# Attention stage of a graph network: raw turned x with centred weights, scores of the neighbours by way of DRAM, and a small setup

## The chip, the cores and the metric

The kernel runs on all 8 cores of one Trainium2 chip. Each core does the attention and the state-space layer for all 16 batches, and the last two layers only for its own 64 of the 512 nodes. The metric is the device time in microseconds of the slowest core. The engines are TensorE (PE in the profile; its weight loads are PEld), VectorE (DVE), ScalarE (ACT), GpSimd (POOL) and SyncE (SP), which issues most of the DMAs.

## The reference, cut to what matters

Four layers follow one another, each added to x. The change touches the first, a graph attention over a normalized x, and small constants of the later ones:

```python
h  = layernorm(x)                          # (16, 512, 128), over the last axis
Wh = h @ W                                 # W: (128, 128)
s1, s2 = Wh @ a1, Wh @ a2                  # one number per node
e  = leaky_relu(s1[:, :, None] + s2[:, None, :], 0.2)
e  = where(adj == 0, -inf, e)              # adj: (512, 512), the same for all batches
x  = x + softmax(e, axis=-1) @ Wh          # layer 1
h2 = layernorm(x)                          # goes into the Mamba-2 block
```

## The kernel before, in words

A batch is 512 nodes by 128 features, held as four tiles of 128 nodes (T = 4) with the nodes on the partitions. `setup` loads the adjacency matrix, the node identity of the core (`own`), all of x and the weights. It makes the scaled Laplacian L, the mask NEGM (0 or -1e30), the weights of the attention with a column for s1 (WEXT, 129 wide) and a 128-wide copy of the s2 weights (WA2B), the statistics of the first six batches, the folded output weights WF, and the first power of L on the core's own columns. All engines meet at the end of the block, and SyncE belongs to it with its queue of loads.

`attention` is one block in which every engine has its order of work written out by hand, with semaphores between them. The loop variable b counts batches, and each engine's pass b holds parts of several batches:

- GpSimd normalizes x (`norm`, L398), and raises variances to the power -0.5 (`x_rstd`, `make_rstd`).
- TensorE turns the normalized tiles (`transposes`, L552), ScalarE copies them to SBUF (`keep_ht`). `project` (L559, L564) then gives s2 spread over all partitions, 128 x 512 in one PSUM bank, and Wh with s1. Both are made three batches ahead.
- VectorE adds the mask to s2 and takes the maximum of each row (`mask`, L432), two batches ahead. ScalarE applies the leaky ReLU with s1 as bias (`leaky`) and the exponential with its sum (`exp`).
- TensorE turns the probabilities (`turn`, L572), four 128 x 128 blocks for each of the four tiles, into two PSUM banks. They are copied to SBUF (`evacuate`, L669 and L452): tile 1 by VectorE, tiles 0, 2 and 3 by ScalarE. `mix` (L581) multiplies them by Wh.
- VectorE divides, adds x (`update`, L463), takes the statistics of the result (`stats`, `means`, `keep`) and normalizes it (`norm2`, L502) for the next layer. TensorE turns that (`transposes2`, L593), ScalarE copies it (`keep_ht2`), TensorE makes the time steps of the Mamba block (`step_products`, L599), and VectorE adds a bias (`keep_dt`, L507), which frees the bank.
- In batches 4, 5, 7, 8, 10 and 11 TensorE makes half of a further power of L on the own columns (`own_rows`, L609), in half of the bank of the turned tiles.

The order on VectorE in pass b is: evacuate(b, 1), keep_dt(b-3), keep_wh(b+2), mask(b+2) four times, update(b-1), tops(b+2), x_stats(b+5), norm2(b-2), stats, means and keep(b-1). That on TensorE is: turn(b, 0), turn(b, 1), step_products(b-3), own_rows, mix(b, 0), turn(b, 2), mix(b, 1), transposes(b+3), turn(b, 3), mix(b, 2), project(b+3), transposes2(b-2), mix(b, 3).

## Time and profile before

| | us |
|---|---|
| median of 3 runs | 702.73 |
| lowest and highest run | 702.27 and 745.86 |
| the profiled execution | 705.0 |
| span of its slowest core (6) | 703.3 |
| spans of all cores | 693.0 to 703.3 |
| core 6, busy: PE, PEld, DVE, ACT, POOL | 617.8, 530.4, 543.8, 460.9, 408.2 |
| setup, attention, the rest, on core 6 | 0 to 26, 26 to 212, 212 to 703 |

The profile is of one execution and of its slowest core. The span runs from the first to the last instruction; the execution's own time has a little around it. In the time order, instructions of the same line that follow one another are one row with their count, and lengths overlap, as engines take the next instruction before the last one is out: differences of starts are the cost, not the lengths. An fp32 product shows as two instructions. What is in brackets is the idle time of the engine ahead of the row and what ended it.

### The profile page before, as it was taken

Reading aid. Unit: us, or ns where it says so; the run is one execution under the profiler, and the core shown is the slowest. Engines: PE = TensorE matmul, PEld = TensorE weight load, DVE = VectorE, ACT = ScalarE, POOL = GpSimd, SP = SyncE. Lnnn points to the kernel's source line nnn. Section 1 sums busy time; section 2 is a strip of 40 time slices with the busy share of each in tenths; the row PEclk is TensorE's granted clock in tenths of the full one; section 3 lists DMA queues with packets and bytes.
Section 4 is the critical chain, followed back from the end, with each engine's and each line's share of the span. In section 5 each row is a group of like instructions: output and inputs, shape, how many; then the busy total and the mean of one; then the engine's idle time right before and its main releaser. Section 6 shows DMA issues by size and latency. Waiting matters only on the chain. (4 is left out here: it accounts for less than half of the span.)

```text
span 703.3 us, 13818 instructions; the slowest of 8 cores (693.0 to 703.3 us)
## 1 busy us (share of the span) xinstructions
PE 617.8 (88%) x3959; PEld 530.4 (75%) x3959; DVE 543.8 (77%) x1561; ACT 460.9 (66%) x944; POOL 408.2 (58%) x574
## 2 busy tenths in 40 slices
PE   3579999999976989999999999999987979987884
PEld 3368998989864778888888888888874567875562
DVE  5338979777757678999999999999964667724896
ACT  1188887878827678888888888888842223405572
POOL 3622554451331378888888998888895452401452
PEclk9989999999976699999999999999995989998898
DMA  7720000000000000000000000000000000000001
GB/s 193 188 73 1 1 1 2 1 1 1 1 1 24 5 9 11 11 11 10 11 12 10 11 12 10 12 11 11 9 1 0 1 0 2 1 0 1 1 1 30
DMA packets 21290, 12.24 MB, mean 17 GB/s; under 512 B 5048, under 2 KB 19360, under 8 KB 21216
## 3 DMA queue, kind: packets, MB, share of 16 engines
q1 hardware_dynamic: 19584, 11.10, 6.3%
q8 instruction: 33, 0.54, 0.3%
q10 hardware_dynamic: 1632, 0.27, 0.2%
q14 instruction: 41, 0.34, 0.2%
HBM read 8.47 MB, written 0.79 MB: 13 GB/s over the span
## 5 line engine op out<-in xcount | busy, mean ns | idle before, releaser
L1235 DVE SCALAR_TENSOR_TENSOR mb_conv<-mb_b_proj,conv_w,mb_conv 128x511 f32<-128x511 f32 (+1 forms) x141 | 104.2, 743 | 7.2 <-ACT mb_conv L1028 4.6
L581 PE MATMUL gat_b_o<-gat_wh,gat_probs_t 128*128 128x128 f32 x512 | 72.1, 285 | 4.8 <-ACT gat_probs_t L669 4.3
L922 PEld LDWEIGHTS mb_b_y<-mb_xdt,mb_seg_exp 128*128 128x128 f32 x512 | 68.8, 195 | 3.6
L1187 POOL TENSOR_TENSOR mb_y_gated<-mb_y,mb_z 128x256 f32<-128x256 f32 x64 | 51.7, 808 | 33.7 <-DVE mb_y L1285 32.7
L581 PEld LDWEIGHTS gat_b_o<-gat_wh,gat_probs_t 128*128 128x128 f32 x512 | 65.4, 200 | 6.2 <-ACT gat_probs_t L669 6.1
L922 PE MATMUL mb_b_y<-mb_xdt,mb_seg_exp 128*128 128x64 f32 x512 | 65.4, 272 | 0.0
L1247 DVE TENSOR_TENSOR mb_seg_exp<-mb_seg_exp,mb_xh 128x512 f32<-128x512 f32 x64 | 56.2, 879 | 5.9 <-ACT mb_seg_exp L1061 5.9
L1168 POOL TENSOR_TENSOR mb_xdt<-mb_xh,dt 128x256 f32<-128x256 f32 x64 | 40.6, 634 | 24.6 <-ACT mb_xh L1073 17.3
L1061 ACT ACTIVATE mb_seg_exp<-mb_b_seg 128x512 f32<-128x512 f32 x64 | 38.3, 598 | 18.4 <-PE mb_b_seg L887 17.5
L1170 POOL TENSOR_TENSOR mb_xd<-mb_xh,d_wide 128x256 f32<-128x256 f32 x64 | 48.0, 751 | 0.0
L654 ACT ACTIVATE gat_leaky<-gat_masked,gat_wh 128x512 f32<-128x512 f32 x64 | 45.5, 716 | 2.1
L1750 ACT ACTIVATE ode_z_turned<-ode_b_z 128x512 f32<-128x512 f32 x16 | 9.6, 597 | 56.1 <-PE ode_b_z L91 56.1
L937 PE MATMUL mb_b_yt<-mamba_w_out_lin,mb_yt 128*128 128x128 f32 x256 | 43.9, 296 | 2.6 <-ACT mb_yt L1078 2.6
L663 ACT ACTIVATE gat_probs<-gat_leaky,gat_exp_bias 128x512 f32<-128x512 f32 x64 | 45.5, 714 | 0.0
L1169 POOL TENSOR_TENSOR mb_xw<-mb_xh,dt_decay_out 128x256 f32<-128x256 f32 x64 | 45.3, 708 | 0.0
L1835 POOL TENSOR_TENSOR ex_hw<-ex_r,router_wide 128x512 f32<-128x512 f32 x16 | 24.8, 1551 | 35.2 <-ACT ex_r L1947 21.2
L432 DVE CUSTOM_DVE_ANT_0 gat_masked<-gat_b_s,neg_mask 128x512 f32<-128x512 f32 x64 | 40.2, 684 | 5.2 <-PE gat_b_s L559 5.2
L1078 ACT ACTIVATE mb_yt<-mb_b_yt 128x256 f32<-128x256 f32 x64 | 24.1, 376 | 27.9 <-PE mb_b_yt L931 27.9
L390 POOL TENSOR_TENSOR rstd<-rstd,minus_half 128x4 f32<-128x4 f32 x10 | 10.5, 1046 | 53.1 <-DVE rstd L476 53.1
L405 POOL TENSOR_TENSOR X<-X,b_lin_wide 128x512 f32<-128x512 f32 x16 | 20.3, 1270 | 35.1 <-DVE mamba_h L502 33.9
L937 PEld LDWEIGHTS mb_b_yt<-mamba_w_out_lin,mb_yt 128*128 128x128 f32 x256 | 36.4, 200 | 5.3 <-ACT mb_yt L1078 4.1
L1194 POOL TENSOR_TENSOR mb_rms<-mb_rms,minus_half 128x1 f32<-128x1 f32 x64 | 38.1, 595 | 3.8 <-ACT mb_square L1087 3.6
(333 smaller groups left out, 1988.4 us busy)
## 6 DMA issues: line engine op xcount, KB each, us to landing
X<-in_x SPq DMA_DIRECT2D x16, 256.0 KB, 6.3
mb_ct<-mb_xbc SPq DMA_DIRECT2D x16, 128.0 KB, 2.2
seg_rows_in<-cum_rows SPq DMA_DIRECT2D x128, 2.0 KB
adj<-in_adj SPq DMA_DIRECT2D x4, 256.0 KB, 4.8
w<-in_L_ffn_W SPq DMA_DIRECT2D x2, 512.0 KB
seg_rows_in<-cum_rows SPq DMA_DIRECT2D x64, 4.0 KB
w<-in_L_ffn_Wo SPq DMA_DIRECT2D x1, 512.0 KB
out<-ex_out SPq DMA_DIRECT2D x2, 256.0 KB, 2.4
```

What stands on the lines that cost most here:

```text
L432: dve.tensor_tensor_reduce(ZM[u][:, t, :], b_s2[:, :], m.NEGM[:, t, :], 1.0, 3 * NEG, ALU.add, ALU.max, TOP[u][:, t:t + 1]).then_inc(S("ma ...
L581: mm = pe.matmul(b_o[u][:, t * P:(t + 1) * P], PT[t % 2][:, s, :], WH[b % RING][:, s, 0:128], start=(s == 0), stop=(s == T - 1))
L654: act.activation(V[:, t, :], ZM[u][:, t, :], ACT.Prelu, bias=WH[b % RING][:, t, 128:129], alpha=LEAK)\
L663: act.activation(PS[u][:, t, :], V[:, t, :], ACT.Exp, bias=BIAS[u][:, 1, t:t + 1], accum_out=SUM[b % RING][:, t:t + 1]).then_inc(S("exped" ...
L922: mm = pe.matmul(bank[:, HD * h:HD * h + HD], ES[q % 4][:, h, :], XDT[q % 2][:, HD * h:HD * h + HD], start=True, stop=True)
L937: mm = pe.matmul(b_yt[:, 256:384], YT[q % 2][:, g, :], m.WF[:, g, :], start=(g == 0), stop=(g == 1))
L1168: pool.tensor_tensor(heads(XDT[k][:, :]), xh, over_heads(m.DTS, q), ALU.mult).then_inc(S("x_scaled"), 1)
L1169: pool.tensor_tensor(heads(XW[k][:, :]), xh, over_heads(m.DD, q), ALU.mult).then_inc(S("x_scaled"), 1)
L1170: pool.tensor_tensor(heads(XD[q % 3][:, :]), xh, m.DH[:, :].unsqueeze(2).broadcast_to([P, HEADS, HD]), ALU.mult).then_inc(S("x_scaled"), 1)
L1187: pool.tensor_tensor(YG[q % 2][:, 0:INNER], Y[q % 2][:, :], ZS[b % 2][:, c, :], ALU.mult).then_inc(S("y_ready"), 1)
L1235: op = dve.scalar_tensor_tensor(out=dst, in0=bank_of(b, k)[:, 0:N - back], scalar=m.CW[:, g, 3 - back:4 - back], in1=dst, op0=ALU.mult, op ...
L1247: dve.tensor_tensor(es, es, XH[q % 3][:, 320:448].unsqueeze(1).broadcast_to([P, HEADS, P]), ALU.mult).then_inc(S("m_ready"), 1)
```

## The change

The host now gives x twice: `x_rows` with the four tiles of a batch side by side in rows of 2 KB, and `x_turned`, the raw x with features on the partitions. The weights are centred instead of x: W minus its column means. So TensorE multiplies raw turned x by centred weights, and the factor 1/std of each node is applied when Wh is copied out of PSUM (`keep_wh`, a product with a broadcast column on VectorE, two scaled copies on ScalarE). `norm`, `transposes` and `keep_ht` are gone.

WEXT gets a 130th column, s2, in place of the 512-wide product. Per batch SyncE stores that column to DRAM as one row of 512 numbers (`s2_rows`), waits for it, and loads the row into all 128 partitions (S2, two buffers). `mask` reads S2.

Setup keeps the small products of the attention weights and the first loads; adj is loaded straight into NEGM. L, its diagonal, the mask, WF, the statistics of the first batches and the first own power are made in the attention block, and own_rows has eight halves, in batches 1, 2, 4, 5, 7, 8, 10 and 11, in a bank of its own. The remaining loads are issued by SyncE between the scores of the batches.

`project(b+3)` moves on TensorE from ahead of transposes2 to behind turn(b, 1). ScalarE makes all four evacuations of a batch. `means` writes to MV directly, without the copy of L96.

```diff
+def load_x(sp, m, IN, b):
+    sp.dma_start(m.X[:, b * N:(b + 1) * N], IN["x_rows"][b]).then_inc(m.x_loaded[b // 2], 16)
+
+
+def load_xt(sp, m, IN, b):
+    sp.dma_start(m.XT[b % 4][:, :], IN["x_turned"][b]).then_inc(m.xt_loaded[b % 4], 16)
...
             def _(sp):
+                load_xt(sp, m, IN, 0)
+                load_x(sp, m, IN, 0)
+                load_x(sp, m, IN, 1)
+                load_xt(sp, m, IN, 1)
                 for t in range(T):
-                    sp.dma_start(ADJ[:, t, :], IN["adj"][t * P:(t + 1) * P, :]).then_inc(S(f"adj_loaded{t}"), 16)
...
-                    load_x(b)
-
-                for dst, src in ((m.WIN[:, :], IN["L0_ffn_W_in"]), (m.DTB[:, :], wide(IN["L0_ffn_dt_bias"], 4)),
-                                 (m.BLIN[:, :], wide(IN["L0_ffn_b_lin"], 128)), (m.AH[:, :], wide(IN["L0_ffn_A_log"], 4))):
-                    sp.dma_start(dst, src).then_inc(S("soon_loaded"), 16)
...
+                pe.wait_ge(S("weights_loaded"), 16 * 2)
+                pe.transpose(b_turn[:, 0:128], W0[:, :], m.IDENT[:, :]).then_inc(S("turned"), 1)
+                pe.wait_ge(S("turned_copied"), 1)
+                pe.matmul(b_small[:, 0:2], WT[:, :], A12[:, :], start=True, stop=True).then_inc(S("small_products"), 1)
+                pe.wait_ge(S("w_raw"), 2)
+                pe.matmul(b_small[:, 256:386], m.ONES[:, :], WRAW[:, :], start=True, stop=True).then_inc(S("w_sums"), 1)
...
+                def s2_rows(b):
+                    sp.wait_ge(S("wh_ready0"), b + 1)
+                    sp.wait_ge(S("wh_ready1"), b + 1)
+                    sp.dma_start(m.s2[b].rearrange("(t p) -> p t", p=P), WH[b % RING][:, :, 129]).then_inc(S("s2_stored"), 16)
+                    sp.wait_ge(S("s2_stored"), 16 * (b + 1))
+                    wait(sp, S("masked"), (b - 1) * T)
+                    sp.dma_start(S2[b % 2][:, :], wide(m.s2[b], N)).then_inc(S(f"s2_loaded{b % 2}"), 16)
+
+                load_xt(sp, m, IN, 3)
+                sp.dma_start(m.RT[:, :, 0, :], IN["own"].rearrange("(t p) f -> p t f", p=P)).then_inc(S("own_loaded"), 16)
+                later = later_loads(m, IN)
+                n = 0
+                for b in range(B):
+                    s2_rows(b)
+                    if b == 0:
+                        for dst, src in ((m.WIN[:, :], IN["L0_ffn_W_in"]), (m.DTB[:, :], wide(IN["L0_ffn_dt_bias"], 4)),
+                                         (m.BLIN[:, :], wide(IN["L0_ffn_b_lin"], 128)), (m.AH[:, :], wide(IN["L0_ffn_A_log"], 4))):
+                            sp.dma_start(dst, src).then_inc(S("soon_loaded"), 16)
+                    if b + 4 < B:
+                        load_x(sp, m, IN, b + 4)
+                        load_xt(sp, m, IN, b + 4)
+                    while b and n < len(later) and n < 3 * b:
+                        dst, src = later[n]
+                        sp.dma_start(dst, src).then_inc(m.later_loaded, 16)
+                        n += 1
+                sp.wait_ge(m.later_loaded, 16 * len(later))
...
                 def keep_wh(b):
                     dve.wait_ge(S("wh_product"), b + 1)
+                    dve.wait_ge(S("x_rstd"), b + 1)
                     wait(dve, S("mixed"), (b - RING + 1) * T)
-                    dve.tensor_copy(WH[b % RING][:, 0:2, :], b_wh[0][:, 0:260].rearrange("p (t n) -> p t n", t=2)[:, :, 0:129])\
+                    dve.tensor_tensor(WH[b % RING][:, 0:2, :], b_wh[0][:, 0:260].rearrange("p (t n) -> p t n", t=2),
+                                      m.RSTD[:, b * T:b * T + 2].unsqueeze(2).broadcast_to([P, 2, 130]), ALU.mult)\
                        .then_inc(S("wh_ready0"), 1)
 
                 def mask(b, ts):
                     u = b % 2
-                    dve.wait_ge(S("s2_ready"), b + 1)
+                    dve.wait_ge(S(f"s2_loaded{u}"), 16 * (b // 2 + 1))
                     for t in ts:
                         wait(dve, S("leaky_made"), (b - 2) * T + t + 1)
-                        dve.tensor_tensor_reduce(ZM[u][:, t, :], b_s2[:, :], m.NEGM[:, t, :], 1.0, 3 * NEG, ALU.add,
+                        dve.tensor_tensor_reduce(ZM[u][:, t, :], S2[u][:, :], m.NEGM[:, t, :], 1.0, 3 * NEG, ALU.add,
                                                  ALU.max, TOP[u][:, t:t + 1]).then_inc(S("masked"), 1)
 
                 def tops(b):
...
+
+                x_stats(0)
+                x_stats(1)
+                keep_wh(0)
+                for t in range(T):
+                    laplacian(t)
+                keep_wh(1)
+                no_edges()
+                for t in range(T):
+                    diagonal(t)
+                dve.wait_ge(S("mask_known"), 1)
+                mask(0, range(T))
+                tops(0)
+                x_stats(2)
+                keep_wh(2)
+                mask(1, range(T))
+                tops(1)
+                out_weights()
+                x_stats(3)
+                x_stats(4)
+                dve.wait_ge(S("soon_loaded"), 16 * 4)
                 dve.tensor_copy(DTB16[:, :].rearrange("p (t h) -> p t h", t=T),
-                                m.DTB[:, :].unsqueeze(1).broadcast_to([P, T, HEADS]))
-                for b in range(2):
-                    mask(b, range(T))
-                    keep_wh(b)
-                    tops(b)
+                                m.DTB[:, :].unsqueeze(1).broadcast_to([P, T, HEADS])).then_inc(S("dt_bias"), 1)
                 for b in range(B + 3):
-                    if b < B:
-                        evacuate(b, 1)
+                    if b == 3:
+                        dve.wait_ge(S("dt_bias"), 1)
                     if 3 <= b < B:
...
                 def project(b):
-                    u = b % 2
-                    pe.wait_ge(S("ht_ready"), b + 1)
-                    wait(pe, S("masked"), b * T)
-                    pe.matmul(b_s2[:, :], m.WA2B[:, :], HTS[u][:, :], start=True, stop=True).then_inc(S("s2_ready"), 1)
+                    pe.wait_ge(m.xt_loaded[b % 4], 16 * (b // 4 + 1))
                     wait(pe, S("wh_ready0"), b)
                     wait(pe, S("wh_ready1"), b)
                     for t in range(T):
                         at = 130 * (t % 2)
-                        mm = pe.matmul(b_wh[t // 2][:, at:at + 129], HTS[u][:, t * P:(t + 1) * P], m.WEXT[:, :],
+                        mm = pe.matmul(b_wh[t // 2][:, at:at + 130], m.XT[b % 4][:, t * P:(t + 1) * P], m.WEXT[:, :],
                                        start=True, stop=True)
                     mm.then_inc(S("wh_product"), 1)
...
+                project(0)
+                project(1)
+                pe.wait_ge(m.out_w_loaded, 16 * 3)
+                for g in range(2):
+                    mm = pe.transpose(b_own[:, 128 * g:128 * g + 128], m.WO[:, g, :], m.IDENT[:, :])
+                mm.then_inc(S("wo_turned"), 1)
+                project(2)
+                pe.wait_ge(S("wo_copied"), 1)
+                for g in range(2):
+                    mm = pe.matmul(b_own[:, 256 + 128 * g:384 + 128 * g], WOT[:, 128 * g:128 * g + 128], m.WL[:, :],
+                                   start=True, stop=True)
+                mm.then_inc(S("wf_product"), 1)
                 for b in range(B + 3):
                     if b < B:
                         turn(b, 0)
                         turn(b, 1)
+                    if b + 3 < B:
+                        project(b + 3)
                     if 3 <= b:
                         step_products(b - 3)
                     if b in OWN_HALVES:
-                        pe.wait_ge(S("dt_raw"), b - 2)
                         own_rows(OWN_HALVES[b])
                     if b < B:
                         mix(b, 0)
                         turn(b, 2)
                         mix(b, 1)
-                    if b + 3 < B:
-                        transposes(b + 3)
-                    if b < B:
                         turn(b, 3)
                         mix(b, 2)
-                    if b + 3 < B:
-                        project(b + 3)
                     if 2 <= b <= B + 1:
...
                 def keep_wh(b):
                     act.wait_ge(S("wh_product"), b + 1)
+                    act.wait_ge(S("x_rstd"), b + 1)
                     wait(act, S("mixed"), (b - RING + 1) * T)
-                    act.activation(WH[b % RING][:, 2:4, :], b_wh[1][:, 0:260].rearrange("p (t n) -> p t n", t=2)[:, :, 0:129], ACT.Copy)\
-                       .then_inc(S("wh_ready1"), 1)
+                    for t in (2, 3):
+                        q, at = b * T + t, 130 * (t - 2)
+                        mm = act.activation(WH[b % RING][:, t, :], b_wh[1][:, at:at + 130], ACT.Identity, scale=m.RSTD[:, q:q + 1])
+                    mm.then_inc(S("wh_ready1"), 1)
...
+                keep_wh(2)
+                act.wait_ge(S("soon_loaded"), 16 * 4)
+                act.activation(m.AH[:, :], m.AH[:, :], ACT.Exp)
                 for t in range(T):
                     exp(0, t)
                     leaky(1, t)
                 for b in range(B + 3):
                     if b < B:
                         evacuate(b, 0)
-                    if b + 2 < B:
-                        keep_wh(b + 2)
+                        evacuate(b, 1)
                     if b + 1 < B:
                         exp(b + 1, 0)
+                    if b + 3 < B:
+                        keep_wh(b + 3)
+                    if b + 1 < B:
                         exp(b + 1, 1)
                     if b in OWN_HALVES:
                         keep_own(OWN_HALVES[b])
...
                 m.NEGM = sb("neg_mask", P, T, N)
-                m.WEXT = sb("gat_w_ext", P, 129)
-                m.WA2B = sb("gat_wa2_wide", P, P)
+                m.WEXT = sb("gat_w_ext", P, 130)
+                m.XT = [sb(f"x_turned{k}", P, N) for k in range(4)]
+                m.SG = sb("alpha_scaled", P, 3, T)
+                m.WO = sb("mamba_out_w", P, 2, 128)
+                m.WL = sb("mamba_lin_w", P, 128)
+                m.NW = sb("mamba_norm_w", P, 2)
+                m.s2 = nc.dram_tensor("s2_rows", (B, N), F32, kind="Internal").ap()
...
+    x = np.asarray(inputs["x"], dtype=np.float32)
+    arrays["in_x_rows"] = np.ascontiguousarray(x.reshape(B, T, P, D).transpose(0, 2, 1, 3)).reshape(B, P, N)
+    arrays["in_x_turned"] = np.ascontiguousarray(x.transpose(0, 2, 1))
```

## Rows read from the trace of the kernel before

**Rows 1.** Window of 12 us: PE, PEld, DVE, ACT, POOL busy (count); clock, DMA share, GB/s.

```profile
128.00:140.00 12.00, 11.85 (x102) 11.29 (x102) 9.84 (x47) 9.90 (x22) 5.25 (x8) 1.00 0.00 1
```

**Rows 2.** Time order of the start: start, length (us), engine, line, operation, [idle before].

```profile
0.79 1.82 SPq L185 DMA_DIRECT2D adj<-in_adj  x4
...
14.58 10.79 SPq L188 DMA_DIRECT2D X<-in_x  x10
...
26.15 0.17 DVE L510 COPY dt_bias_wide<-dt_bias 128x16 f32<-128x16 f32 x1 [3.86 <-PEq L110]
...
31.26 0.69 DVE L432 CUSTOM_DVE_ANT_0 gat_masked<-gat_b_s,neg_mask 128x512 f32<-128x512 f32 x1 [4.94 <-PE gat_b_s L559]
...
35.27 0.69 DVE L432 CUSTOM_DVE_ANT_0 gat_masked<-gat_b_s,neg_mask 128x512 f32<-128x512 f32 x1 [0.24 <-PE gat_b_s L559]
...
44.25 2.08 PE L581 MATMUL gat_b_o<-gat_wh,gat_probs_t 128*128 128x128 f32 x8 [3.43 <-ACT gat_probs_t L669]
...
53.73 1.04 PE L572 MATMUL gat_b_pt<-ident,gat_probs 128*128 128x128 f32 x8
```

**Rows 3.** Time order of TensorE (PE), batches 8, 9 and the start of 10.

```profile
125.93 2.00 PE L609 MATMUL gat_b_turn<-own_rows_turned,L 128*128 128x64 f32 x16 [0.27 <-DVE dt_raw L507]
...
133.56 0.60 PE L593 MATMUL gat_b_turn<-ident,mamba_h 128*128 128x128 f32 x4
...
134.89 1.04 PE L572 MATMUL gat_b_pt<-ident,gat_probs 128*128 128x128 f32 x8
...
140.96 1.02 PE L559 MATMUL gat_b_s<-gat_ht,gat_wa_wide 128*128 128x512 f32 x2
141.82 1.05 PE L564 MATMUL gat_b_wh<-gat_w_ext,gat_ht 128*128 128x129 f32 x8
142.90 1.01 PE L593 MATMUL gat_b_turn<-ident,mamba_h 128*128 128x128 f32 x4
143.74 1.06 PE L581 MATMUL gat_b_o<-gat_wh,gat_probs_t 128*128 128x128 f32 x8
144.63 1.04 PE L572 MATMUL gat_b_pt<-ident,gat_probs 128*128 128x128 f32 x8
```

**Rows 4.** Time order of VectorE (DVE) in batch 9.

```profile
136.85 0.42 DVE L424 COPY gat_wh<-gat_b_wh 128x258 f32<-128x258 f32 x1
137.18 0.68 DVE L432 CUSTOM_DVE_ANT_0 gat_masked<-gat_b_s,neg_mask 128x512 f32<-128x512 f32 x1
...
139.62 0.17 DVE L458 RECIPROCAL gat_recip<-gat_sum 128x4 f32<-128x4 f32 x1
...
141.14 0.86 DVE L470 BATCH_NORM_STATS2 gat_x_stats<-X 128x6 f32<-128x128 f32 x4
...
142.40 1.11 DVE L502 TENSOR_SCALAR mamba_h<-X,mean_var,rstd 128x128 f32<-128x128 f32 x4
```

**Rows 5.** Time order of TensorE: batch 11 starts, the last batch ends.

```profile
157.33 1.04 PE L572 MATMUL gat_b_pt<-ident,gat_probs 128*128 128x128 f32 x8
...
199.97 1.01 PE L599 MATMUL gat_b_turn<-mamba_in_w,mamba_HT 128*128 128x4 f32 x8
```

**Rows 6.** Instructions of one line: count, then shortest, median and longest in ns.

```profile
L1222 DVE TENSOR_TENSOR mb_hts_low<-mamba_HT,mb_hts_high x16: 679/679/1127, 213.7 to 488.6; 128x512 fp32r<-128x512 f32 x16
...
L1247 DVE TENSOR_TENSOR mb_seg_exp<-mb_seg_exp,mb_xh x64: 677/788/1220, 236.9 to 523.8; 128x512 f32<-128x512 f32 x64
```

**Rows 7.** DMA issues: tiles, queue, count, KB each, median us from issue to landing.

```profile
mb_ct<-mb_xbc SPq DMA_DIRECT2D x16, 128.0 KB, 2.2
...
own_rows_turned<-in_own SPq DMA_DIRECT2D x1, 128.0 KB, 8.6
...
alpha<-in_L_gnn_alpha_train ACTq DMA_DIRECT2D x1, 2.0 KB, 4.2
```

**Rows 8.** Busy time in a window of 2 us, columns as in rows 1.

```profile
150.00:152.00 2.00, 2.00 (x12) 2.00 (x11) 1.97 (x13) 0.60 (x1) 0.00 (x0) 0.50 0.00 0
```

**Rows 9.** The page: what the DMA engines moved, in 40 slices of 17.6 us.

```profile
GB/s 193 188 73 1 1 1 2 1 1 1 1 1 24 5 9 11 11 11 10 11 12 10 11 12 10 12 11 11 9 1 0 1 0 2 1 0 1 1 1 30
```

250 lines of the change are left out of this document (85 added, 165 removed).

## The prediction

> **What bounds the kernel now.** I read the page's head and the cores first (core 6 ends last, with 703.3 us of span; its execution took 705.0 us, the median of the runs is 702.73), then busy time in short windows, then the time order of the attention stage (26 to 212 us), since the change touches only that and the setup ahead of it. In a window of steady work TensorE is busy 11.85 of 12 us, ScalarE 9.90, VectorE 9.84 [rows 1]. That looks like a stage held by TensorE alone; the time order says that only part of its batches are.
>
> Four stretches matter. **The start**: SyncE issues loads until 14.58 + 10.79 = 25.4, so attention begins at 26.15; the first neighbour mask (L432) starts at 31.26, that of batch 1 at 35.27, the first mix (L581) at 44.25, and batch 1 at 53.73 [rows 2]. I count a batch from its first turn (L572, x8). **A batch without own rows**: 134.89 to 144.63 is 9.74 us [rows 3]. Its h2 transposes (L593, 142.90) last 1.01 where those at 133.56 took 0.60: they wait for norm2 [rows 3]. There is a closed chain: step_products ends (136.5), VectorE does keep_dt, keep_wh (136.85), four masks (137.18), update (139.62), x_stats (141.14), norm2 (142.40), which feeds L593, then mix(b,3) at 143.74, the turns at 144.63, and step_products again [rows 3, 4]. Norm2 to the next norm2 is one period, 9.74. **A batch with own rows** has 16 more products (L609 at 125.93, 2.00 long, 1.84 from start to next start, behind a wait of 0.27 for keep_dt) [rows 3] and TensorE sets its 11.05. **The end**: the last five batches run from 157.33 to 199.97 [rows 5].
>
> So per batch two clocks compete: TensorE's own work (11.05 with own rows, so 11.05 - 1.84 - 0.27 = 8.94 without) and the VectorE chain (9.74).
>
> **The change, part by part.**
> *TensorE work removed.* The transposes of x (four, 0.44 from start to start, as at 133.56 and the mix behind) and the 512-column score product (L559, 140.96 to 141.82, 0.86) go: 1.30 per batch. TensorE's own sum falls to 8.94 - 1.30 = 7.6, or 9.5 with own rows. One more column in L564 is nothing: its 0.89 is the same for 128 and 129 columns, as in the mix from 143.74 to 144.63 [rows 3].
> *Project moved.* L564 (0.89) leaves its place ahead of L593, outside the chain, and stands between the turns and step_products, inside it. keep_dt stays behind step_products, and keep_wh, masks, update, x_stats and norm2 stay behind keep_dt on VectorE. The chain gets 0.89 longer: 9.74 + 0.89 = 10.63.
> *VectorE work removed.* The copy of tile 1 (L452) runs before keep_dt, while VectorE waits for step_products anyway; the statistics copy (L96) comes after norm2. Neither is in the chain: cost and gain nothing. The new keep_wh multiplies by a broadcast column where it copied; from 136.85 to 137.18 it is 0.33, a product of that size 0.3 to 0.45: I take 0.
> *Masks from SBUF.* Their second operand leaves PSUM. Nearest rows: two SBUF operands, 512 wide, L1222 median 679 ns against 684 now, L1247 median 788, up to 1220 [rows 6]. I take 679, no change, since POOL, whose norm() is gone, has only a power and add_bias left, neither beside the masks. Upper end +0.1 each, 0.4 per batch. The Trainium skill (VectorE: DVE Perf Modes, "Two Vector instructions with no wait between them") has a second SBUF read interface shared with GpSimd; by it the masks would tend to L1247 whenever POOL runs.
> *ScalarE.* It gains a tile copy (about 0.5 apart) and loses the copy of turned x (0.5); keep_wh becomes two scaled copies, about +0.3. At 9.90 of 12 now [rows 1] it needs some 8.4 per batch, under 10.6: hidden. Queued behind its wait for L593 (keep_ht2) are an exponential, a leaky and evacuate(b+1,0), 2.5 us in all; TensorE has mix, turns, project and step (3.6) meanwhile. Covered.
> *Scores through DRAM.* Per batch: a store of 512 four-byte pieces, a wait on SyncE, a 256 KB broadcast load. Nearest rows to landing: 512 four-byte pieces under load, alpha 4.2; a quiet 128 KB copy, mb_ct 2.2; worst in the crowd, own rows 8.6 [rows 7]. I take 2.5 + 3 and 0.9 of issue, 6.4. It starts with keep_wh(b+3) and is needed one batch later, so up to about 10.6 is free. Behind it on SyncE stand both loads of a batch (0.5 MB) and three weight loads; they end before the next store. The Trainium skill (DMA: Bandwidth & Descriptors, "Specifications") says transfers under 512 B are read, modified and written, which speaks against this store; by it the 2.5 would go towards 4.2, still free.
> *Own rows.* Two halves (2 x 1.84) move from setup to batches 1 and 2, where TensorE then has 8.5: 8.4 and 9.65 for those batches, against 8.02 and 9.45.
>
> Sum of the loop, from batch 1: 8.4 + 9.65 + 8 x 10.63 (batches 3 to 10, with own rows or not) + 9.45 + 9.4 + 8.15 + 6.96 + 6.65 = 143.7. Batches 11 and 12 have no x_stats (1.26 less in the chain), 13 no project and no keep_wh, the last two are as now. Before: 199.97 - 53.73 = 146.2, of which 1.65 is one fall of the granted clock to 1.2 GHz (batch 10 took 157.33 - 144.63 = 12.70, where 11.05 is usual, and the window at 150 shows 0.50 [rows 8]). At equal clock 144.6. **Gain 0.9 only**: own-row batches win 0.4 each, plain ones lose 0.9.
>
> **The start.** Setup now needs only the small products; weights land near 7.3 (6 us after issue, between alpha's 4.2 and own rows' 8.6), four short steps bring 10.3, the block's end 0.8: attention at 11. SyncE's 12 loads at 0.45 (1.82 / 4 [rows 2]) fit. x_stats and the power put keep_wh(0) at 14. But 3 MB stand in the queue before the first score store; at the 193 GB/s of the profile's first slice [rows 9] they drain at 18; store and load then end near 21, which starts mask 0 (10 earlier). For batch 1 another 1.15 MB (first load, W_in, x and turned x) go ahead: near 29 (6 earlier). In the old kernel the first mix comes 9.0 after mask 1. Now exp(0,0) no longer waits for it, only the leaky and exponential pairs: 6.7. First mix 35.7 (8.5 earlier). Batch 0 sheds 2.6 of projection but ScalarE's four copies hold it at 7.0 instead of 9.5. Batch 1 starts at 42.7: **gain 11.0**, with 6 (both landings as own rows) to 15 (landings as mb_ct) as ends.
>
> Total 11.9: the profiled execution 705.0 - 11.9 = 693.1; its usual distance to the median is 2.3, so 690.8. From 212 us on nothing changes.
>
> **Rivals.**
> (a) *TensorE's own work sets the loop.* If norm2 came early enough, batches 3 to 10 would be 5 x 9.5 + 3 x 8.4 = 72.7 instead of 85.0: 678. For it: the windows, 99% busy [rows 1]. Against it: the stretched L593 [rows 3]. Chance 0.12.
> (b) *The granted clock falls.* In plain batches TensorE now idles 2.6 us before L593. Ahead of 44.25 it idled 3.43, and its mix there took 2.08 where 1.06 is usual: it ran at half the clock [rows 2, 3]. Three such batches (3, 6, 9), with 3.6 us of chain at half clock, give back 11: 702. Against: the wait is shorter than that one, and the batch at 134.89, with a short wait, kept the full clock. Chance 0.16.
> (c) *The start is held by the DMA queue.* Gain 6 less 2 of slower batches: 699. Chance 0.12.
> (d) *Masks slow*, 0.4 on ten batches, by the shared interface above or otherwise: 695. Chance 0.06.
> (e) **Slower than before**: the round trip through DRAM becomes the chain. Over two batches one trip and one chain (10.3) must fit, so it decides from 10.6; each microsecond beyond costs 0.5 on 12 batches. At 12.6 all gain is gone, at 15 the kernel is 2% slower; with both landings at 8.6, 17.2, it is 731. Against: mb_ct at 2.2 in the quiet part. Chance 0.06.
> (f) *The change does not do what it says*, a shorter setup: x_stats and the score trips would take up all that the loads free. Its time is that of (c) and its chance is counted there.
>
> **Numbers.** The forecast, the sum above, 691, has 0.48, with 685 to 697 as its own spread. 2%, 14 us, is about what can be told from no change: 688.7 is the line. Faster: 0.12 of (a) and somewhat under half of the forecast, 0.20: 0.32. Slower: (e), 0.06. Same: 0.62. The range leaves out half of (a), (e) and a little else: 679 to 706.
>
> **What would show it.** L593 waiting for norm2 in every batch from 3 to 10, spaced 10.6 alike with and without own rows; step_products 0.9 later after the turns; mask never waiting for its scores after batch 2; batch 1 near 43; masks at 0.68; the score load landing within 7 us of the store's issue. Batches of 9.5 and 8.4 speak for (a); granted clock under 1 in batches 3, 6, 9 for (b); waits of L432 on a DMA after batch 3 for (e). I would be wrong above all if the trip is slow or the start is not set by these loads.

## The result, and the profile of the changed kernel

The changed kernel takes **885.04 us** (median of four runs, 883.2 to 888.74), the kernel before 703.38 beside it: ratio 1.2596, 95% interval 1.2537 to 1.2655. It is 26% slower where 691 was forecast, outside the range and on the other side of it. The profiled execution took 886.35 us, core 1 ending last with a span of 884.6. In some executions of the runs below the cores of one die show a lower granted clock and take longer, so the undisturbed execution is read where there is one (store_wide 691.18 and not 716.43, store_spaced 696.61 and not 718.28, store_alone 720.52 and not 737.01, load_distinct 834.81, though its profile is of the other, 834.09), and of alone_row there is none, so that its times give only the size.

The page of the profile, busy time and the granted clock in 40 slices:

```profile
PE 627.6 (71%) x3865; PEld 545.9 (62%) x3865; DVE 532.2 (60%) x1535; ACT 466.8 (53%) x960; POOL 378.6 (43%) x497
...
PEclk9996776776777777787999999999999979998897
```

TensorE is busy for 71% of the span. From slice 4 to 17 (66 to 376 us) its granted clock is at 0.6 to 0.7 of full speed on average, which in the attention of the kernel before happened in single places [rows 8]; it idles again and again there. The attention stage holds the whole loss. The step products that closed it but for two at 199.97 [rows 5] start at 386.63, 186.7 us later, and the span is 181.3 longer. Of the 186.7, 35.7 lie ahead of batch 1, which starts at 89.46 in place of 53.73 [rows 2], and the other 151 in the loop. From the start of batch 1 to that of batch 14 (373.19) a batch takes 283.73 / 13 = 21.8 us on average; the last two take 6.8 and 6.65.

```profile
89.46 1.38 PE L530 MATMUL gat_b_pt<-ident,gat_probs 128*128 128x128 f32 x8
...
386.63 1.01 PE L559 MATMUL gat_b_turn<-mamba_in_w,mamba_HT 128*128 128x4 f32 x8
```

The waits of the engines (us in total, times, longest):

```profile
DVE gat_masked L369 <- DMA gat_s_rows<-s_rows: 173.3, 16, 19.2
ACT gat_leaky L617 <- DVE gat_top L369: 168.2, 16, 19.4
...
PE gat_b_o L539 <- ACT gat_probs_t L632: 130.4, 14, 15.7
```

The mask's group on the page (busy us, mean ns of one, idle time before it):

```profile
L369 DVE CUSTOM_DVE_ANT_0 gat_masked<-gat_s_rows,neg_mask 128x512 f32<-128x512 f32 x64 | 40.5, 688 | 173.3 <-DMA gat_s_rows<-s_rows 173.3
```

The waits of SyncE's queue:

```profile
SPq L307 <- DMA s_rows<-gat_wh: 193.9, 14, 17.9
...
SPq L303 <- ACT gat_wh L640: 6.4, 3, 2.4
```

VectorE waits 173 us, in all 16 batches, for the row of scores to be loaded; ScalarE waits for VectorE's mask, TensorE for ScalarE's turned probabilities. SyncE waits 194 us for its own store to land, 13.9 each on this core and 13.9 to 17.7 over the eight, and only three times for ScalarE to have wh ready. So SyncE is the head of the line. Its queue in order of time (start, duration, line, DMA), one batch:

```profile
210.99 0.39 SPq L304 DMA_DIRECT2D s_rows<-gat_wh  x1
225.46 0.35 SPq L307 DMA_DIRECT2D gat_s_rows<-s_rows  x1
225.86 2.88 SPq L158 DMA_DIRECT2D X<-in_x_rows  x1
228.79 0.42 SPq L162 DMA_DIRECT2D x_turned<-in_x_turned  x1
...
232.79 0.39 SPq L304 DMA_DIRECT2D s_rows<-gat_wh  x1
249.23 0.35 SPq L307 DMA_DIRECT2D gat_s_rows<-s_rows  x1
```

From store to store it is 232.79 - 210.99 = 21.8 us: 14.5 until the store has landed and the load of the row is issued, then 7.3 to issue that load and five further DMAs, after which the next store goes out at once, because wh has long been waiting. The issues are slow too: two of them take 2.88 and 2.57. In store_wide, a run below with a quick store, the same row load and five DMAs of this batch are issued in 2.3 us (100.66 to 102.95). VectorE meanwhile, with the idle time and its releaser in brackets:

```profile
227.42 0.43 DVE L360 TENSOR_TENSOR gat_wh<-gat_b_wh,rstd 128x260 f32<-128x260 f32 x1
238.91 0.69 DVE L369 CUSTOM_DVE_ANT_0 gat_masked<-gat_s_rows,neg_mask 128x512 f32<-128x512 f32 x1 [11.06 <-DMA gat_s_rows<-s_rows]
```

and TensorE:

```profile
229.42 0.60 PE L530 MATMUL gat_b_pt<-ident,gat_probs 128*128 128x128 f32 x4
240.90 2.08 PE L539 MATMUL gat_b_o<-gat_wh,gat_probs_t 128*128 128x128 f32 x8 [10.88 <-ACT gat_probs_t L632]
```

keep_wh is done at 227.85, the masks start at 238.91, 13.5 after the issue of their load at 225.46. TensorE, idle for 10.88, comes back at half its clock: 2.08 for a mix of 1.06. While the store is awaited the core's DMA engines have next to nothing to do; with the row load and the loads of x in flight they are busy for a quarter of the time (the last two columns are the DMA share and GB/s):

```profile
215.00:224.00 9.00, 6.49 (x32) 6.07 (x33) 6.43 (x35) 5.89 (x13) 3.32 (x3) 0.54 0.00 0
225.00:238.00 13.00, 5.02 (x45) 4.78 (x44) 0.54 (x2) 1.61 (x7) 0.00 (x0) 0.83 0.24 63
```

In the first window a store of 2 KB is outstanding, and the records show no DMA engine at work on it.

The page's DMA issues (number, KB each, median us from issue to landing):

```profile
x_turned<-in_x_turned SPq DMA_DIRECT2D x16, 256.0 KB, 10.9
X<-in_x_rows SPq DMA_DIRECT2D x16, 256.0 KB, 11.9
gat_s_rows<-s_rows SPq DMA_DIRECT2D x16, 256.0 KB, 12.9
```

A 256 KB load takes 11 to 13 us here, and 6.3 in the crowded start of the kernel before. The mask instruction is what it was, 688 ns on average, 0.68 us before [rows 4].

### The profile page after: what moved, and what is told of

Read it like the earlier page. It is cut to its first block and busy times, and to the rows that moved or that the text cites. A ratio compares the mean times of both kernels' runs of the same rounds, so it can differ in the third digit from the quotient of the medians.

```text
span 884.6 us, 13540 instructions; the slowest of 8 cores (871.6 to 884.6 us)
## 1 busy us (share of the span) xinstructions
PE 627.6 (71%) x3865; PEld 545.9 (62%) x3865; DVE 532.2 (60%) x1535; ACT 466.8 (53%) x960; POOL 378.6 (43%) x497
## 3 DMA queue, kind: packets, MB, share of 16 engines
q1 hardware_dynamic: 26496, 19.52, 13.9%
## 5 line engine op out<-in xcount | busy, mean ns | idle before, releaser
L539 PE MATMUL gat_b_o<-gat_wh,gat_probs_t 128*128 128x128 f32 x512 | 95.9, 349 | 132.0 <-ACT gat_probs_t L632 130.4
L539 PEld LDWEIGHTS gat_b_o<-gat_wh,gat_probs_t 128*128 128x128 f32 x512 | 87.1, 256 | 135.6 <-ACT gat_probs_t L632 133.7
L369 DVE CUSTOM_DVE_ANT_0 gat_masked<-gat_s_rows,neg_mask 128x512 f32<-128x512 f32 x64 | 40.5, 688 | 173.3 <-DMA gat_s_rows<-s_rows 173.3
L334 POOL TENSOR_TENSOR rstd<-rstd,minus_half 128x4 f32<-128x4 f32 x16 | 16.5, 1032 | 266.3 <-DVE rstd L408 266.3
L1203 DVE SCALAR_TENSOR_TENSOR mb_conv<-mb_b_proj,conv_w,mb_conv 128x511 f32<-128x511 f32 (+1 forms) x141 | 104.3, 744 | 6.5 <-ACT mb_conv L996 3.9
L530 PE MATMUL gat_b_pt<-ident,gat_probs 128*128 128x128 f32 x256 | 44.3, 316 | 39.8 <-ACT gat_probs L626 39.8
L530 PEld LDWEIGHTS gat_b_pt<-ident,gat_probs 128*128 128x128 f32 x256 | 38.2, 171 | 40.5 <-ACT gat_probs L626 40.5
L632 ACT ACTIVATE gat_probs_t<-gat_b_pt 128x512 f32<-128x512 f32 x64 | 36.6, 587 | 12.5 <-PE gat_b_pt L530 8.3
L439 DVE TENSOR_TENSOR dt_raw<-gat_b_turn,dt_bias_wide 128x16 f32<-128x16 f32 x15 | 2.6, 174 | 61.2 <-PE gat_b_turn L559 37.9
## 6 DMA issues: line engine op xcount, KB each, us to landing
x_turned<-in_x_turned SPq DMA_DIRECT2D x16, 256.0 KB, 10.9
X<-in_x_rows SPq DMA_DIRECT2D x16, 256.0 KB, 11.9
gat_s_rows<-s_rows SPq DMA_DIRECT2D x16, 256.0 KB, 12.9
```

The costliest lines, as they stand in the source:

```text
L530: mm = pe.transpose(b_pt[t % 2][:, s * P:(s + 1) * P], PS[b % 2][:, t, s * P:(s + 1) * P], m.IDENT[:, :])
L539: mm = pe.matmul(b_o[u][:, t * P:(t + 1) * P], PT[t % 2][:, s, :], WH[b % RING][:, s, 0:128], start=(s == 0), stop=(s == T - 1))
L1203: op = dve.scalar_tensor_tensor(out=dst, in0=bank_of(b, k)[:, 0:N - back], scalar=m.CW[:, g, 3 - back:4 - back], in1=dst, op0=ALU.mult, op ...
```

## The experiments

Each edit is against the changed kernel unless it says otherwise. A time without an interval rests on one to three executions. Several runs leave out the true scores, as their edits show, and are read for their time alone.

### Is it the trip at all, and which half of it?

scores_free:

```diff
-  sp.dma_start(m.s2[b]..., WH[b % RING][:, :, 129])      # store, and its wait
-  sp.dma_start(S2[b % 2][:, :], wide(m.s2[b], N))
+  if b < 2: sp.dma_start(S2[b % 2][:, :], IN["x_rows"][b])
```

> The changed kernel without its trip through DRAM: the column of s2 is not stored, and each of the two score buffers is loaded once, from x, so that masks take wrong numbers and never wait. SyncE keeps its waits for keep_wh and all loads of x. Theory A (the trip alone makes the kernel slow, the rest is as predicted): 691 us, between 683 and 700, the L593-like transposes of batches 3 to 10 spaced 10.6 alike. Theory B (project inside the chain or the loads of x twice cost most): stays above 800. If TensorE's own work sets the loop instead of the chain: about 678.

load_distinct: the store stays, the load reads 128 rows of the input, `IN["x_rows"][b]`, in place of one row 128 times.

> The store of s2 and the wait for it stay; the load behind it takes 128 different rows of 2 KB (a batch of x) instead of one row 128 times, so masks take wrong numbers. Theory C (128 reads of one row are slow, 13 us): the load lands in 3 to 4 us, and if C is all, the store too gets quick and the kernel nears 700. Theory D (the store of 512 four-byte pieces is slow, and holds SyncE 14 us a batch): the store still takes 10 to 14 us and a batch some 19, near 815 us.

store_wide: the same row of DRAM is stored as four pieces of 512 bytes.

```diff
-  sp.dma_start(m.s2[b].rearrange("(t p) -> p t", p=P), WH[b % RING][:, :, 129])
+  sp.dma_start(m.s2[b].rearrange("(t p) -> t p", p=P), WH[b % RING][0:T, 0, 0:P])
```

> The store writes the same 2 KB row in DRAM in four pieces of 512 bytes, from four partitions of Wh, instead of 512 pieces of four bytes; the row holds wrong numbers. The broadcast load and all waits stay. Theory D: the store lands in 2 to 3 us, SyncE is free, one trip is 16 us, a batch 13, the kernel 725. Theory C: the store is quick but the load still takes 13, or both are slow as before and the kernel stays near 885.

load_only: no store, and the load spreads one row of the input, `wide(IN["x_rows"][b, 0], N)`.

> No store: after its waits SyncE loads one row of x (2 KB, never written by the kernel) into all 128 partitions. Masks take wrong numbers. Theory C: the load still takes 8 to 13 us, though nothing writes near it. If instead it lands in 3 to 4 us, the read is slow only behind the write of the same row, and the kernel comes near 691.

**Measured.** scores_free 689.2 us (ratio 0.9756, 0.9709 to 0.9803); load_distinct 834.81; store_wide 691.18; load_only 691.76. The answers of the DMA view, first of scores_free, then of load_distinct:

```profile
X<-in_x_rows SPq DMA_DIRECT2D x16, 256.0 KB, 2.8
```

```profile
X<-in_x_rows SPq DMA_DIRECT2D x16, 256.0 KB, 9.3
gat_s_rows<-in_x_rows SPq DMA_DIRECT2D x16, 256.0 KB, 8.8
```

**What follows.** All but the trip does what was forecast: 689.2 against 691. Reading one row 128 times is not the cost (load_only), and changing that load leaves most of the loss (load_distinct). With the same number of bytes in four pieces the loss is gone (store_wide, where I had expected 725). The store of 512 four-byte pieces is the cause, and it slows the loads of x as well: 2.8 us with no trip at all, 5.6 with the row load alone (load_only), 9.3 to 11.9 with the slow store. In store_wide the queue shows how short the wait for a store can be (29.6 us in 16 waits, 1.85 on average):

```profile
156.50 0.25 SPq L304 DMA_DIRECT2D s_rows<-gat_wh  x1
157.67 0.35 SPq L307 DMA_DIRECT2D gat_s_rows<-s_rows  x1
```

### What about the pieces is slow: their size, their number, or that they are neighbours?

store_spaced: each 4-byte piece goes to a stretch of 512 bytes of its own; the load reads an input row as in load_only.

```diff
-  m.s2 = nc.dram_tensor("s2_rows", (B, N), F32, kind="Internal").ap()
+  m.s2 = nc.dram_tensor("s2_rows", (B, N, 128), F32, kind="Internal").ap()
-  sp.dma_start(m.s2[b].rearrange("(t p) -> p t", p=P), WH[b % RING][:, :, 129])
+  sp.dma_start(m.s2[b, :, 0].rearrange("(t p) -> p t", p=P), WH[b % RING][:, :, 129])
```

> The changed kernel with the 512 four-byte pieces of a batch stored 512 bytes apart (each in its own 512 bytes of DRAM) in place of side by side in one row of 2 KB; the broadcast load reads an input row in place of them, and is still issued after the store has landed. If writes of neighbouring pieces wait for each other in the memory (several pieces in one line, each read, modified and written), spacing them makes the store land within some 3 us and the time goes to about 692 to 704. If it is the number of pieces, or the size of each, the store still takes 9 to 15 us and the time stays at 830 to 885.

store_spaced64: the same with `(B, N, 16)`, 64 bytes apart.

> As the store with its pieces 512 bytes apart, but 64 bytes apart. If what waits is pieces that share 64 bytes of DRAM (or less), the store lands in about 2 us again and the time is 690 to 708. If it is pieces that share a larger stretch (256 or 512 bytes), it takes 7 us or more and the time stays above 760.

store_quarter: only tile 0's column, 128 pieces side by side.

> The changed kernel with a store of one tile's column only: 128 pieces of 4 bytes, side by side, instead of 512; the broadcast load reads an input row, still issued after the store has landed. If the cost goes with the pieces, the store lands after about a quarter of 11 to 14 us plus a fixed 1.5 to 2, so 4 to 5.5 us, and the time is 690 to 715. If it is a fixed delay of a store with small pieces, it stays near 10 us and the time above 800.

**Measured.** store_spaced 696.61, store_spaced64 701.18, store_quarter 785.26 us. The landing of the spaced stores, 512 and then 64 bytes apart:

```profile
s_rows<-gat_wh SPq DMA_DIRECT2D x16, 2.0 KB, 2.0
```

```profile
s_rows<-gat_wh SPq DMA_DIRECT2D x16, 2.0 KB, 2.3
```

The pages of the changed kernel and of store_spaced64 count the same DMA packets, and so the store had as many pieces of the same size in both:

```profile
DMA packets 28201, 20.65 MB, mean 23 GB/s; under 512 B 14008, under 2 KB 20128, under 8 KB 28128
```

```profile
DMA packets 28201, 20.65 MB, mean 30 GB/s; under 512 B 14008, under 2 KB 20128, under 8 KB 28128
```

SyncE's wait for the store of 128 neighbours:

```profile
SPq L307 <- DMA s_rows<-gat_wh: 174.3, 16, 14.6
```

**What follows.** 512 pieces of 4 bytes land in 2.0 to 2.3 us once each has 64 bytes to itself. A quarter of the pieces, side by side, still makes SyncE wait 10.9 us each (174.3 / 16); I had expected a quarter of the cost or a fixed one. Beside load_distinct, which also reads the input behind the store and waits 10.1 to 14.4 each over its cores, the 8.6 to 10.9 of this run are nearer to fixed. So neither the size nor the number by itself is slow: it is pieces that lie side by side, closer than 64 bytes. Distances between 4 and 64 bytes were not run. In the source the pieces lie on neighbouring partitions. What in the memory or the DMA engines makes them wait for each other was not seen.

### The store by itself, and what adds to it

store_alone: the kernel before, with this in its first stage and nothing that reads the row (the copies of wh four batches on wait for the store):

```diff
+  for b in range(B):
+      sp.wait_ge(S("wh_ready0"), b + 1); sp.wait_ge(S("wh_ready1"), b + 1)
+      sp.dma_start(m.s2[b].rearrange("(t p) -> p t", p=P), WH[b % RING][:, :, 128]).then_inc(S("s2_stored"), 16)
+      sp.wait_ge(S("s2_stored"), 16 * (b + 1))
```

> The kernel before, with one thing added in its first stage: after the copies of each batch's wh, SyncE stores one column of it (512 pieces of 4 bytes, from 128 partitions) to a row of DRAM and waits for it; nobody reads the row, the loads of x are not moved. The copies of wh four batches on wait until the store has read. If such a store is slow by itself (my theory), it lands 9 to 15 us after its issue in every batch, with no other transfer in flight, and the time stays within 2% of the kernel before (batches of 9.5 us and four buffers: at most some 30 us late at the end if it takes 14, so up to 730). If it is slow in the changed kernel only because the loads of x are moved into the loop and share the queue, it lands here within 3 us, as my prediction took it.

store_no_x: the changed kernel, its x of batches 4 to 15 loaded behind batch 0's scores, the turned x not again.

> The changed kernel with its store of 512 four-byte pieces and its broadcast load of that row, but without loads of x in the loop: x of batches 4 to 15 is loaded right behind batch 0's scores, and the turned x of batches 4 to 15 is not loaded at all (the projections read the first four again, so the output is another). If the slow store by itself holds the loop, SyncE's round stays store 7 to 9, load issue and its own 4 us landing, and the masks wait: batches of some 11 to 13 us and 715 to 750 us in all. If the store is slow only behind the loads of x, it lands in 2 to 3 us and the time is 690 to 705. If the store takes 14 us whatever is ahead of it, the time stays above 800.

alone_row: store_alone with, per batch, a load of the stored row into a tile that nobody reads (`wide(m.s2[b], N)`).

> The kernel before with, in its first stage, the store of 512 four-byte pieces per batch and, behind it, the load of that row for all 128 partitions into a tile that nobody reads. If a store is slowed by loads of just stored rows (its own or other cores'), it lands in 12 to 18 us in place of 7 to 9 and the row load takes 9 to 13 us, as in the changed kernel; the copies of wh four batches on then wait for the store, and the time is 780 to 880. If the store only costs what it costs alone, it stays at 7 to 9 us, the load at 4, and the time at 715 to 740.

alone_input: the same load from an input row.

> The same with the load reading a row of the input, which nobody stores, in place of the row just stored. If any load of a row beside the stores slows both, the numbers are those of the run with the stored row. If it is the read of the row just stored, the store stays at 7 to 9 us and the load at 4 to 5 us, and the time at 715 to 745.

**Measured.** store_alone 720.52, store_no_x 868.34, alone_row 858.33, 873.07 and 900.44, alone_input 744.77 us. SyncE's waits on core 0 for its store in store_alone and in store_no_x, then for store and row load in alone_row and in alone_input:

```profile
SPq L386 <- DMA s_rows<-gat_wh: 91.6, 11, 17.9
```

```profile
SPq L307 <- DMA s_rows<-gat_wh: 234.2, 15, 26.1
```

```profile
SPq L390 <- DMA s_rows<-gat_wh: 167.1, 15, 14.4
SPq L44 <- DMA scratch_rows<-s_rows: 104.3, 14, 13.2
```

```profile
SPq L44 <- DMA scratch_rows<-in_x: 74.0, 12, 10.6
SPq L390 <- DMA s_rows<-gat_wh: 53.4, 12, 7.6
```

**What follows.** With no load of its core beside it the store still takes 91.6 / 11 = 8.3 us (6.7 to 8.5 over the cores), not the 2.5 of the sum. That in the changed kernel it only queues behind the loads of x is not so: without those SyncE waits 234.2 / 15 = 15.6 us. Loads of rows just stored add most: in alone_row the waits for store and row load come to 167.1 / 15 + 104.3 / 14 = 18.6 us per batch, and with an input row in the load's place to 53.4 / 12 + 74.0 / 12 = 10.6. There the wait for the store, 4.5, is shorter than alone and that for the load the longer of the two, where I had expected 7 to 9 and a load of 4 to 5; why stays open. Reading back is not all of it: load_distinct, which never reads the stored row but has the loads of x in the loop, also waits 10.1 to 14.4 for its store, and its time is 834.81. Nor does it fall on all cores alike: in the execution of alone_row at 858.33, cores 4 and 5 ended at 738.7 and 742.1 us, with waits for the store of 90.9 / 15 = 6.1 and 61.5 / 13 = 4.7, the other six at 850 to 857. Whether a core is slowed by its own row or by those of others stays open; no run had the cores do different things.

### The chain of VectorE, and whole kernels without the slow store

project_back: scores_free with the projection outside VectorE's round again.

```diff
-  if b + 3 < B: project(b + 3)          # ahead of step_products(b - 3)
+  if b + 4 < B: project(b + 4)          # behind mix(b, 2), ahead of transposes2(b - 2)
```

> The run without the trip through DRAM (masks read two input rows that are loaded once), with one thing undone: the projection of batch b + 4 stands behind mix(b, 2) again, as before the change, and so outside VectorE's round of a batch, in place of batch b + 3's ahead of the step products. If that round (10.66 us with the projection's 0.89 in it) sets the plain loop, as my prediction has it, batches 3 to 10 fall to some 9.8 to 9.9 us (TensorE's own work, which waited 0.77 us in each, is then the next limit), in sum 6 to 7 us; and if the clock fell in batches 3, 6 and 9 because TensorE had stood idle for 2.3 us there, that goes as well (idle 1.4 us), another 4 to 6 us: 677 to 683 us against some 703 before. If TensorE's work already sets the batch, nothing changes: 687 to 690.

scores_pe, a whole kernel: TensorE spreads the scores into a bank that the masks read; the own rows go to the upper half of b_turn, behind mix(b, 0).

```diff
+  def scores(b):                        # behind mix(b - 3, 2), ahead of transposes2
+      pe.wait_ge(S("wh_ready0"), b + 1); pe.wait_ge(S("wh_ready1"), b + 1)
+      wait(pe, S("masked"), b * T)
+      for t in range(T):
+          mm = pe.matmul(b_s2[:, t * P:(t + 1) * P], WH[b % RING][:, t, 129:130].broadcast_to([P, P]),
+                         m.IDENT[:, :], start=True, stop=True)
+      mm.then_inc(S("s2_ready"), 1)
```

> A whole kernel without the trip through DRAM: the second score of each node, which the projection already gives as column 129 of wh, is spread over the partitions by TensorE (four 128x128 products of that column, broadcast, with the identity) into a bank that the masks read, ahead of the turns of h2; the bank is had by putting the rows of powers into the upper half of b_turn behind mix(b, 0). All else is as in the changed kernel. If the round trip through DRAM is all that was wrong with the change, this comes to the time of the run without it, 686 to 695 us against some 705 before (ratio 0.975 to 0.985); the four products (about 0.9 us a batch) fall where TensorE waits for h2 (0.77 us in batches with rows of powers, 2.3 in the others). If TensorE's work were the bound of a batch, it would be 13 x 0.9 = 12 us slower than that, about 701.

scores_turned, a whole kernel that keeps the trip but stores rows of 512 bytes:

```diff
+  pe.matmul(b_wh[0][0:T, 260:388], WH[b % RING][:, :, 129], m.IDENT[:, :], start=True, stop=True)
+  act.activation(S2T[b % 2][:, :], b_wh[0][0:T, 260:388], ACT.Copy)
-  sp.dma_start(m.s2[b].rearrange("(t p) -> p t", p=P), WH[b % RING][:, :, 129])
+  sp.dma_start(m.s2[b].rearrange("(t p) -> t p", p=P), S2T[b % 2][:, :])
```

> A whole kernel that keeps the trip through DRAM but stores whole rows: TensorE turns the four score columns of a batch to 4 rows of 128 (one small product with the identity, behind mix(b, 0)), ScalarE copies them, SyncE stores four pieces of 512 bytes and loads the row for all partitions as the changed kernel does. If only the 4-byte pieces were wrong, the store lands in 1 to 2 us, the load in 3.8, and the time is that of the runs without the slow store, 685 to 693 us (ratio 0.975 to 0.985). If any round trip through DRAM in the loop holds the masks, it is above 710.

turned_back: scores_turned with the projection moved as in project_back.

> The same whole kernel with the projection of batch b + 4 behind mix(b, 2). By the theory of VectorE's round, 6 to 12 us under the kernel with turned scores: 676 to 683 us (ratio 0.96 to 0.972), better than both kernels. If TensorE's work sets the batch, no difference between the two.

pe_back: scores_pe with that move.

> The whole kernel in which TensorE spreads the scores, with the projection of batch b + 4 behind mix(b, 2). VectorE's round is 0.89 us shorter; but TensorE did not wait at all in the batches with rows of powers there (10.67 us each, of which its four spread products are 0.9), so by its work only batches 3, 6 and 9 shorten, by 0.9 each, and the first few a little: 680 to 683 us, ratio 0.968 to 0.973, against 0.975 without the move. If the spread products cost nothing where they stand, it comes to the 676 us of the run without the trip.

**Measured**, with ratio and interval:

| kernel | us, median | ratio to before | batch 1 starts | batches 5 to 7 last |
|---|---|---|---|---|
| scores_free (no trip) | 689.2 | 0.9756 (0.9709 to 0.9803) | 38.05 | 33.66 |
| project_back (no trip) | 676.4 | 0.9587 (0.9555 to 0.9620) | 39.45 | 29.33 |
| scores_turned (whole) | 700.55 | 0.9919 (0.9893 to 0.9946) | 46.94 | 33.67 |
| turned_back (whole) | 690.75 | 0.9792 (0.9760 to 0.9823) | 45.11 | 29.37 |
| scores_pe (whole) | 684.95 | 0.9751 (0.9715 to 0.9786) | 38.98 | 32.00 |
| pe_back (whole) | 682.31 | 0.9647 (0.9590 to 0.9704) | 38.19 | 30.76 |

Each interval is against the runs of the kernel before on the same chip. TensorE at the h2 transposes of a batch and at the turns of the next, in scores_free (batch 5 with own rows, then batch 6 without):

```profile
88.36 1.01 PE L550 MATMUL gat_b_turn<-ident,mamba_h 128*128 128x128 f32 x4 [0.77 <-DVE mamba_h L433]
...
90.10 1.04 PE L529 MATMUL gat_b_pt<-ident,gat_probs 128*128 128x128 f32 x8
...
99.03 1.01 PE L550 MATMUL gat_b_turn<-ident,mamba_h 128*128 128x128 f32 x4 [2.29 <-DVE mamba_h L433]
...
101.18 1.92 PE L529 MATMUL gat_b_pt<-ident,gat_probs 128*128 128x128 f32 x8
```

of scores_pe in the same two batches:

```profile
87.94 1.01 PE L556 MATMUL gat_b_turn<-ident,mamba_h 128*128 128x128 f32 x4
...
89.67 1.04 PE L534 MATMUL gat_b_pt<-ident,gat_probs 128*128 128x128 f32 x8
...
98.60 1.01 PE L556 MATMUL gat_b_turn<-ident,mamba_h 128*128 128x128 f32 x4 [1.40 <-DVE mamba_h L429]
...
100.34 1.04 PE L534 MATMUL gat_b_pt<-ident,gat_probs 128*128 128x128 f32 x8
```

and of project_back, where batch 6 without own rows comes first and then batch 7 with them:

```profile
93.36 1.00 PE L550 MATMUL gat_b_turn<-ident,mamba_h 128*128 128x128 f32 x4 [0.50 <-DVE mamba_h L433]
...
95.09 1.04 PE L529 MATMUL gat_b_pt<-ident,gat_probs 128*128 128x128 f32 x8
...
103.13 1.01 PE L550 MATMUL gat_b_turn<-ident,mamba_h 128*128 128x128 f32 x4
...
104.87 1.04 PE L529 MATMUL gat_b_pt<-ident,gat_probs 128*128 128x128 f32 x8
```

**What follows.** Where the clock holds, the period is 10.67 with and without own rows, and with or without four more products a batch on TensorE (scores_pe, 89.67 to 100.34 and on to 111.01): VectorE's round sets it. With the projection outside it is 9.78 in batches of both kinds (85.32 to 95.09 to 104.87), 0.89 less. Where TensorE has waited 2.29 us for h2, the turns behind it take 1.92 in place of 1.04, at half the clock; behind a wait of 1.40 they keep 1.04. The wait is not all that decides: in the kernel before the clock fell in batch 10 [rows 8] behind a wait of 0.27. The spread products of scores_pe stand where TensorE would idle and cost nothing there: its batches 3 to 10 last 85.77, where the sum had 85.0. Together the shorter round and the kept clock end project_back's stage 13.5 us before that of scores_free (the first product of the next stage starts at 188.15 and 201.68). In pe_back TensorE's own work is next: 10.49 with own rows, with h2 transposes that wait for nothing and last 0.60, as in batch 5:

```profile
86.88 0.60 PE L556 MATMUL gat_b_turn<-ident,mamba_h 128*128 128x128 f32 x4
```

My expectations for scores_turned and turned_back were missed, both by 7 to 8 us (700.55 and 690.75, at most 693 and 683 expected), though the step between them, 9.8, is as expected. In batches 5 to 7 the loop is that of the runs without a trip; batch 1 starts 9 and 6 us later and batch 4 14 and 13. In SyncE's queue the second store stands behind the loads of x and of weights, and the row load behind it goes out 7.5 us after it:

```profile
21.05 0.30 SPq L306 DMA_DIRECT2D s_rows<-gat_s_turned  x1
28.51 0.33 SPq L309 DMA_DIRECT2D gat_s_rows<-s_rows  x1
```

scores_pe and pe_back beat both kernels. pe_back is the best of those that compute everything: 682.31 us, 3.5% under the kernel before. Its interval and that of scores_pe just miss each other, and the two were measured on different chips; the move is worth 2.6 us there.

## Why the prediction was wrong

**The step that failed is "Scores through DRAM"**, its first term. I took 2.5 us for the store (and 6.4 for the trip) from alpha's 4.2 and mb_ct's 2.2 [rows 7]. The store took 14.5 from its issue to that of the load behind it, 8.3 with nothing beside it, and the load 12.9 in place of 3. Alpha was the wrong neighbour to choose: it also moves 512 pieces of 4 bytes, but it reads them from DRAM; in the other direction, into neighbouring addresses of DRAM, no row of the kernel before showed a price. The bounds from both sides should then have been far apart, and the chance of rival (e) far over 0.06. The load's 3 was nearly right where the store was not in its way (3.8 in store_wide and store_spaced).

The Trainium skill (DMA: Bandwidth & Descriptors, "Specifications") says that transfers under 512 B are read, modified and written. The runs show that the size by itself does not make the cost: the pieces of store_spaced64 are as small and land in 2.3 us.

**Rival (e) is what happened, at a price it did not have.** Its rule, half a microsecond in each of 12 batches for each one beyond 10.6, gives 691 + 0.5 x 12 x (28 - 10.6) = 795 for the measured trip of 14.5 + 13.5 = 28 us. (By its own terms a trip plus a chain of 10.3 must exceed two batches of 10.63, so it begins at 10.96; that changes 2 us.) Of the 90 that are missing, 47 lie in the start, which the rule leaves alone: batch 1 begins at 89.46 where 42.7 was forecast, as the first trips follow one another in SyncE's queue. Another 49 lie in the loop, 297.2 us from there in place of 143.7 + 104, and what follows it is 5 shorter than before. The loop is not the rival's: SyncE waits for its store, and what it issues per batch stands behind that wait. Its own round, 14.5 + 7.3 = 21.8, is the batch up to batch 13, whatever VectorE's chain allows, where the rule has (28 + 10.3) / 2 = 19.2. I had costed what stands behind SyncE's wait as ending before the next store, which holds only while the wait is short; and the issues themselves became slow, 7.3 in place of 2.3.

Point by point, on the runs in which the store is quick:

- **The chain of 10.63** held: 10.66 to 10.76 in batches 3 to 9 of scores_pe (11.01 in batch 10), alike with and without own rows, and 0.89 less without the projection in it. Batches 11 to 15 of store_wide took 9.42, 9.41, 8.20, 6.96 and 6.65, forecast 9.45, 9.4, 8.15, 6.96 and 6.65.
- **TensorE's own work**, 9.5 with own rows: 9.6 by pe_back, whose 10.49 holds 0.9 of spread products and no wait for h2. So rival (a), with this work as the bound, was not the case at 10.67.
- **The start**, batch 1 at 42.7: 43.52 in store_wide, with the first masks at 21.42 and 30.50 where 21 and 29 were forecast; 38 to 39 without a trip.
- **Masks and keep_wh**: 688 ns and 0.43 us, against 679 and "+0" on 0.42. Rival (d) was not the case.
- **Rival (b), the clock**, came true in part beside the forecast: store_wide falls to half behind the waits of batches 3, 6 and 9 (2.58, 2.29 and 2.30 us). Its batches 3 to 10 last 90.83 in place of 85.0, 5.8 us and not 11; the granted clock is the third number from the end:

```profile
107.00:109.00 2.00, 2.00 (x11) 2.00 (x11) 0.00 (x0) 1.38 (x3) 0.84 (x1) 0.50 0.00 0
```

In scores_free the loop from batch 1 is as much slower for it (149.7 in place of 143.7), and the start without a trip 4.65 quicker, so that 689.2 beside 691 is in part luck: two errors cancel.

## What to carry to other kernels

A store into DRAM whose neighbouring 4-byte words come from different partitions is not a small DMA: turn the column on TensorE first, and store rows, or spread it without DRAM at all. When an engine's queue waits for its own DMA, add up that queue's round, wait and issues together, beside the chain of the data. And where a loop is held by one engine's round, ask of each moved step whether it now stands inside it: one step of 0.89 us cost 13 us here (scores_free against project_back), with the clock that it took along.

## What was new about the hardware

- 512 neighbouring 4-byte stores to DRAM, on eight cores at once: 6.7 to 8.5 us alone, 10 to 18 in the loop of the changed kernel (there, in load_distinct and in store_no_x); 128 of them 8.6 to 10.9 in that loop; 512 of them 64 bytes apart 2.3, 512 bytes apart 2.0; the same 2 KB as four pieces 1.2 at best and 1.85 on average.
- They slow other DMAs of the core: 256 KB loads of x 4.6 to 5.6 us beside a row load with a quick store or none, 9.3 to 11.9 beside the slow one; issuing six DMAs 7.3 in place of 2.3. While the store is awaited the core's DMA engines show a share of 0.00.
- One 2 KB row spread over 128 partitions, 256 KB, lands in 3.8 us, no slower than the 256 KB of distinct rows issued right behind it (4.6 to 4.8).
- TensorE after a wait of 2.29 us ran the next turns at half clock (1.92), after 1.40 to 1.50 at full clock (1.04); once, in the kernel before, the clock fell behind a wait of 0.27.
